# Self-attention of one perceiver layer in 64x64 matmul blocks, with densely laid out queries

## The chip, the cores and the metric

The kernel runs on one core of a Trainium2 chip. The core has a matmul engine (TensorE, in the profile PE, its weight loads PEld), a vector engine (VectorE, DVE), an activation engine (ScalarE, ACT), a general engine (GpSimd, POOL) and a queue engine that issues most of the transfers (SyncE, SP). Each engine works through its own instructions in order and waits on semaphores for the others. SBUF is the working memory of 128 partitions; matmuls write to PSUM, 128 partitions of eight banks, a bank being 512 float32 values wide. The metric is the device time of one execution in microseconds (us), as the median of several runs.

## The reference

One layer of a perceiver: cross-attention of 8 x 64 tokens on 8 long contexts, self-attention of 512 tokens in batches of 64, a gated feed-forward network. The change is in the self-attention alone:

```python
q = jnp.einsum('bsd,hpd->bhsp', x, q_w) + q_b      # b 8, s 64, h 16 heads, p 64
k = jnp.einsum('bsd,hpd->bhsp', x, k_w) + k_b
v = jnp.einsum('bsd,hpd->bhsp', x, v_w) + v_b
scores = jnp.einsum('bhqp,bhkp->bhqk', q, k) / jnp.sqrt(jnp.float32(P))
attn = jax.nn.softmax(scores, axis=2)              # over the queries
ctx = jnp.einsum('bhqk,bhkp->bqhp', attn, v)
out = concat @ l_w.T + l_b
```

Every product here is between blocks of 64: 64 queries, 64 keys, 64 elements of a head. The softmax runs over the queries, so a key's row of scores holds what is summed.

## The kernel before

All work is written out by hand, engine by engine, with counting semaphores between the engines; there is no scheduler. About the first 784 us are the cross-attention (a loop over the batches). What follows is straight code. The 512 tokens are four tiles `i` of 128 tokens, and a tile holds two batches, `e` = 0 and 1, in its two halves of 64. The 16 heads are eight pairs `t` of two heads, whose 64 elements each lie in the lower and upper 64 partitions.

Projections of the self-attention (`projection`, list `PROJ`): for the first two token tiles four products for `v`, then eight for `q` and eight for `k`, each into one of four PSUM banks in turn; then the scores of tiles 0 and 1; then the same 20 products for the last two token tiles. Between the `q` projections stand transposes of weights for later (`wt_after`: four transposes into a PSUM bank, ScalarE copies them at reduced precision in `wt_split_hi`, VectorE writes what is left over in `wt_split_lo`). A projection waits until the bank of the projection four earlier has been evacuated (`p_act` counts ScalarE, `p_dve` VectorE).

Queries: `q2` holds for each pair of heads and each batch a block of 128 columns, the first head's 64 queries in the lower 64 partitions and the first 64 columns, the second head's in the upper partitions and the last 64 columns, zeros elsewhere. GpSimd clears the zero half ahead (`q2_zeroed`, two memsets). ScalarE evacuates the lower half of each `q` projection (L590), VectorE the upper half (L901). `k` is evacuated whole by ScalarE (L594), `v` by VectorE (L895).

Scores (`self_scores`, L1264): per pair of heads and batch one matmul of 64 weight columns (the keys) with all 128 rows and 128 columns of `q2`, thanks to the zeros both heads at once. The output halves by `e` lie in the lower and upper partitions. Softmax: VectorE takes the maximum and subtracts it (`soft_shift`, L861, L865), ScalarE exponentiates (`soft_exp`, L580), VectorE sums and divides (`soft_norm`, L870 to L874).

Value products (`self_heads`, L1277): per pair and batch one matmul of 64 rows (the keys of the batch), 128 weight columns (the values of both heads) and 128 columns (the probabilities of both heads). Of its 128x128 output only two 64x64 quarters are wanted, head by head. So the evacuation picks these quarters: for each tile 4 banks x 2 halves = 8 pieces of 64 partitions x 256 on ScalarE (`heads2_hi`, L604, a copy at reduced precision) and as many on VectorE (`heads2_lo`, L882, what is left over). Then `project_self` multiplies a tile's heads by the output weights (L967, 24 matmuls), VectorE adds the result to the residual (`add_y`, L823), makes the layer norm of each tile (`ln_first`, `ln_last`, L646 to L658), and the feed-forward network follows.

The order on TensorE at the end: value products of 0 and 1, scores of 2 and 3, `project_self` of 0 and 1, value products of 2 and 3, `project_self` of 2, transposes, `project_self` of 3. VectorE has in its order: `heads2_lo` of 0 and 1, `soft_shift` of 2 and 3, `soft_norm` of 2 and 3, `add_y` of 0 and 1, `heads2_lo` of 2, layer norm of 0 and 1, `heads2_lo` of 3.

Of the kernel before, what the change touches and what calls it, by code (L numbers as in the profile page):

```python
# [12 lines left out]
P = 128  # L13
# [4 lines left out]
def perceiver_layer(nc, x, ctx, WQ, WK, WV, WO, bO, q_w, q_b, k_w, k_b, v_w, v_b, l_w, l_b,  # L18
# [121 lines left out]
    q2 = sb("q2", [P, NT, NB, P], at=q2_at)  # L140
# [17 lines left out]
    with ExitStack() as es:  # L158
# [4 lines left out]
        HEAD_BANKS = [(2, 3, 0, 1), (4, 5, 6, 7), (0, 1, 6, 7), (2, 3, 4, 5)]  # L163
        SELF_BANK = [4, 6, 0, 2]
        HEAD_ORDER = (0, 2, 1, 3)
        Y_BANK = [[0, 1, 2, 3], [4, 5, 6, 7], [4, 5, 6, 7]]

        def sem(name):
# [7 lines left out]
        ident_zeroed, ident_ready, pads_zeroed, qbd_zeroed, q2_zeroed = (  # L176
            sem("ident_zeroed"), sem("ident_ready"), sem("pads_zeroed"), sem("qbd_zeroed"), sem("q2_zeroed"))
# [35 lines left out]
        def dve_done(u):  # L213

            return sum(kind in "vq" for kind, _, _ in PROJ[:u + 1])
# [110 lines left out]
        def _(pool):  # L326
# [55 lines left out]
            pool.wait_ge(y_filled, NI)  # L382
            for half in range(2):
                lo, hi = half * DH, half * DH + DH
                if half:
                    pool.wait_ge(q2_zeroed, 1)
                else:
                    pool.wait_ge(hp_ready, NI)
                pool.memset(q2[lo:hi, :, :, DH - lo:P - lo], 0.0).then_inc(q2_zeroed, 1)

            pool.wait_ge(q2_zeroed, 2)
# [6 lines left out]
        def _(act):  # L398
# [183 lines left out]
            act.wait_ge(q2_zeroed, 2)  # L582
            for u, (kind, h, t) in enumerate(PROJ):
# [801 lines left out]
```

## Time and profile before

| what | us |
|---|---|
| median of 3 runs (lowest, highest) | 917.06 (916.78, 918.88) |
| profiled execution, its time | 918.22 |
| profiled execution, its span | 916.0 |
| TensorE busy in it | 889.8 (97%) |
| VectorE busy | 522.4 (57%) |
| ScalarE busy | 441.4 (48%) |
| GpSimd busy | 126.6 (14%) |

The span runs from the first to the last instruction; all times in rows are from its start. A row of the timeline gives start, duration, engine, line, operation, output<-inputs and how many instructions were merged; in brackets how long the engine had idled before, and who released it. A float32 matmul leaves two records on TensorE (and two weight loads), a matmul in the reduced type fp32r one.

### The profile page before, as it was taken

To read this page: it belongs to the slowest core of one execution; us is meant where nothing else is said; L and a number is where in the kernel's file an instruction comes from. 1 tells how busy PE (TensorE), PEld (TensorE's weight loads), DVE (VectorE), ACT (ScalarE), POOL (GpSimd) and SP (SyncE) were. 2 spreads that over 40 slices of the span, in tenths; PEclk is the share of its full clock that TensorE was granted. 3 is DMA by queue.
4 is the path that set the end of the run, shared out by engine and by line. 5 is a ranking of instruction groups with operands and counts; after the bars stand their busy time and mean duration, and the time that the engine had idled before them with its cause. 6 is when DMAs were issued, how large, how long until landed. Compare 5 with 4: busy or idle time off the path is not lost.

```text
span 916.0 us, 16004 instructions
## 1 busy us (share of the span) xinstructions
PE 889.8 (97%) x5978; PEld 832.3 (91%) x5978; DVE 522.4 (57%) x1068; ACT 441.4 (48%) x999; POOL 126.6 (14%) x51
## 2 busy tenths in 40 slices
PE   6999999999999999999999999999999999999878
PEld 5899999999999999999999999999999998888778
DVE  6655555555555555565556555555555555678875
ACT  5544544444444544454445444554454444555542
POOL 6600030002200130004000400040000002370000
PEclk9999999999999999999999999999999999999999
DMA  7200010002000100010001000010004001040000
GB/s 244 74 1 1 1 72 1 1 1 73 0 0 0 72 0 0 0 72 0 0 0 68 3 0 0 10 61 0 0 0 138 1 1 47 21 154 1 2 1 24
DMA packets 14193, 26.17 MB, mean 29 GB/s; under 512 B 2760, under 2 KB 12240, under 8 KB 13136
## 3 DMA queue, kind: packets, MB, share of 16 engines
q1 hardware_dynamic: 11504, 25.18, 7.9%
q10 hardware_dynamic: 2656, 0.53, 0.3%
q8 instruction: 23, 0.38, 0.2%
q14 instruction: 10, 0.08, 0.0%
HBM read 25.18 MB, written 0.52 MB: 28 GB/s over the span
## 4 chain that ended last, share of the span: by engine, by line
PE 91%; DVE 6%; ACT 2%; issue 1%; DMA 0%; ACTq 0%; DVEq 0%
PE ps L1047 31%; PE ps L1140 21%; PE ps L1142 11%; PE ps L1032 10%; PE ps L967 6%; PE ps L1038 3%; PE ps L1062 3%; PE ps L1022 2%; PE ps L1055 2%; DVE heads L882 1%; PE ps L1342 1%; DVE xn L658 1%; DVE fp L814 1%; DMA xs<-in_x_dram 0%; PE ps L1161 0%
## 5 line engine op out<-in xcount | busy, mean ns | idle before, releaser
L1047 PE MATMUL ps<-ctxT,qp 128*128 128x400 f32 (+1 forms) x1536 | 333.9, 358 | 0.2
L1140 PE MATMUL ps<-ctxs,probsT 128*128 (+2 forms) x832 | 309.5, 409 | 0.0
L1047 PEld LDWEIGHTS ps<-ctxT,qp 128*128 128x128 f32 x1536 | 264.1, 189 | 4.8 <-DVE ctxT L700 1.9
L1142 PE MATMUL ps<-ctxs,probsT 128*128 (+2 forms) x832 | 231.9, 279 | 0.0
L707 DVE TENSOR_TENSOR probsT<-ps,probsT 128x512 fp32r<-128x512 f32 (+1 forms) x256 | 150.2, 587 | 126.5 <-ACT probsT L457 125.4
L1140 PEld LDWEIGHTS ps<-ctxs,probsT 128*128 128x128 f32 (+1 forms) x832 | 156.6, 188 | 29.2
L457 ACT ACTIVATE probsT<-ps 128x512 fp32r<-128x512 f32 (+1 forms) x256 | 131.9, 516 | 86.9 <-PE ps L1032 86.0
L1142 PEld LDWEIGHTS ps<-ctxs,probsT 128*128 128x128 f32 (+1 forms) x832 | 157.4, 189 | 0.0
L1032 PE MATMUL ps<-ident,probs 128*128 128x128 f32 (+1 forms) x832 | 132.8, 273 | 2.1 <-issue 1.2
L1032 PEld LDWEIGHTS ps<-ident,probs 128*128 128x128 f32 (+1 forms) x832 | 102.1, 140 | 11.9 <-issue 1.8
L467 ACT ACTIVATE probs<-ps,negmax 128x1200 f32<-128x1200 f32 x64 | 80.8, 1262 | 61.2 <-DVE negmax L728 61.2
L352 POOL CAST ctxs<-raw 128x3072 f32 (+3 forms) x16 | 25.2, 1575 | 516.6 <-PE ps L1142 501.3
L721 DVE TENSOR_REDUCE rowmax<-ps 128x1 f32<-128x1200 f32 x64 | 89.5, 1398 | 2.2 <-PE ps L1047 2.2
L733 DVE TENSOR_TENSOR rowsum<-expsum 128x1 f32<-128x1 f32 x64 | 15.7, 245 | 112.7 <-ACT probs L469 112.6
L741 DVE SCALAR_TENSOR_TENSOR o_sb<-ps,rinv,o_lo 128x256 f32<-128x256 f32 x64 | 31.0, 484 | 78.9 <-ACT o_lo L476 78.9
L476 ACT ACTIVATE o_lo<-ps,rinv 128x256 f32<-128x256 f32 x64 | 30.4, 475 | 80.2 <-PE ps L1142 79.5
L357 POOL TENSOR_TENSOR ctxs<-raw,ctxs 128x3072 f32 (+3 forms) x16 | 60.3, 3771 | 2.5 <-POOL ctxs L352 1.1
L481 ACT ACTIVATE oT<-ps 128x256 f32<-128x256 f32 x64 | 24.7, 386 | 64.4 <-PE ps L1055 64.4
L700 DVE TENSOR_TENSOR ctxT<-ps,ctxT 128x512 fp32r<-128x512 f32 (+1 forms) x64 | 35.7, 572 | 26.5 <-ACT ctxT L451 26.2
L485 ACT ACTIVATE headsT<-ps 64x64 f32 (+1 forms) x64 | 13.9, 217 | 73.3 <-PE ps L1062 73.3
L451 ACT ACTIVATE ctxT<-ps 128x512 fp32r<-128x512 f32 (+1 forms) x64 | 32.1, 506 | 31.1 <-PE ps L1022 30.3
L1062 PE MATMUL ps<-oT,WVs 128*128 128x128 f32 x256 | 38.9, 274 | 0.4 <-ACT oT L481 0.4
(101 smaller groups left out, 912.7 us busy)
## 6 DMA issues: line engine op xcount, KB each, us to landing
raw<-in_ctx_dram SPq DMA_DIRECT2D x8, 1536.0 KB
WKs<-in_L_xattn_WK_dram SPq DMA_DIRECT2D x4, 256.0 KB, 5.6
WQs<-in_L_xattn_WQ_dram SPq DMA_DIRECT2D x4, 256.0 KB, 6.5
WVs<-in_L_xattn_WV_dram SPq DMA_DIRECT2D x1, 1024.0 KB, 11.9
nat<-in_L_attn_q_w_dram SPq DMA_DIRECT2D x1, 1024.0 KB, 5.6
nat<-in_L_attn_k_w_dram SPq DMA_DIRECT2D x1, 1024.0 KB, 8.2
nat<-in_L_attn_v_w_dram SPq DMA_DIRECT2D x1, 1024.0 KB, 10.5
WOs<-in_L_xattn_WO_dram SPq DMA_DIRECT2D x1, 1024.0 KB, 5.2
```

The lines of the kernel that those rows point to most:

```text
L357: pool.tensor_tensor(ctxs[0:rows, b % 2, j0:j1, 1, :], raw[0:rows, j0:j1, :], ctxs[0:rows, b % 2, j0:j1, 0, :].bitcast(F32), ALU.subtract) ...
L457: act.activation(probsT[0:rows, 0, j0:j1, :].rearrange("p j n -> p (j n)"), ps[0:rows, ring_bank(i), 0:(j1 - j0) * P], ACT.Copy).then_inc( ...
L467: act.activation(probs[:, par, 0:CL].rearrange("p (c n) -> p c n", c=NC - 1), ps[:, SC:SC + NC - 1, 0:CW], ACT.Exp, bias=negmax[:, par:par ...
L700: dve.tensor_tensor(ctxT[:, 1, :, j0 * P:j0 * P + w], src, ctxT[:, 0, :, j0 * P:j0 * P + w].bitcast(F32), ALU.subtract).then_inc(ring_free ...
L707: dve.tensor_tensor(probsT[0:rows, 1, j0:j1, :].rearrange("p j n -> p (j n)"), ps[0:rows, ring_bank(i), 0:(j1 - j0) * P], probsT[0:rows, 0 ...
L721: dve.tensor_reduce(rowmax[:, par, 0:1], ps[:, SC:SC + NC - 1, 0:CW], AX.XY, ALU.max)
L967: ins = pe.matmul(out, left(a, k), right(c, k), start=(k == 0 and a + c == 0), stop=(k == n - 1 and a == 1))
L1032: ins = pe.transpose(ps[0:r, ring_bank(i), c:c + P], probs[:, t % 2, j * P:j * P + r], ident[:])
L1047: ins = pe.matmul(ps[:, SC + n, 0:w], qp[:, a, k, :], ctxT[:, c, k, n * CW:n * CW + w], start=(r == 0), stop=(r == len(order) - 1))
L1062: ins = pe.matmul(ps[:, MISC, 0:P], WVs[:, k, t * P:(t + 1) * P], oT[:, k, :], start=(k == 0), stop=(k == KD - 1))
L1140: pe.matmul(ps[:, ACC, :], probsT[0:r, 0, j, :], ctxs[0:r, b % 2, j, :, :].rearrange("p a d -> p (a d)"), start=(j == 0), stop=False)
L1142: ins = pe.matmul(ps[:, ACC, 0:D], probsT[0:r, 1, j, :], ctxs[0:r, b % 2, j, 0, :], start=False, stop=(j == NJ - 1))
```

## The change

Scores and value products are now matmuls of 64 rows, 64 weight columns and 64 columns, one for each head, pair and batch: four per pair `t` instead of two, placed by their partitions in the four quarters of the array, in the order (0,0), (1,1), (0,1), (1,0) of batch half `e` and head of the pair `a`. Rows of different halves write to different PSUM banks. `q2` becomes dense, without zeros: GpSimd's memsets go, and ScalarE evacuates each `q` whole, 128 partitions x 256. The value products write nothing that isn't wanted, so a tile's output is two full banks, evacuated in two pieces of 128 x 512 on each engine. The probabilities are laid out by head of the pair, then pair. With fewer banks needed for the value products, the order on TensorE changes at the end: the scores of 2 wait for nothing, `project_self(0)` starts after the scores of 3, and three waits are dropped or split.

```diff
-    q2 = sb("q2", [P, NT, NB, P], at=q2_at)
+    q2 = sb("q2", [P, NT, TOK], at=q2_at)
...
-        HEAD_BANKS = [(2, 3, 0, 1), (4, 5, 6, 7), (0, 1, 6, 7), (2, 3, 4, 5)]
+        HEAD_BANKS = [(2, 3), (6, 7), (6, 7), (2, 3)]
...
-        def heads2_piece(i, c, half, part):
-
-            b, t0, lo = 2 * i + c // 2, (c % 2) * 4, half * DH
-            return (heads2[lo:lo + DH, part, t0:t0 + 4, b * SQ:(b + 1) * SQ],
-                    ps[lo:lo + DH, HEAD_BANKS[i][c], :].rearrange("p (t n) -> p t n", n=P)[:, :, lo:lo + DH])
+        def heads2_dest(i, e, part):
+
+            return heads2[:, part, :, (2 * i + e) * SQ:(2 * i + e + 1) * SQ]
+
+        def heads2_bank(i, e):
+            return ps[:, HEAD_BANKS[i][e], :].rearrange("p (t n) -> p t n", n=SQ)
...
-                pool.memset(q2[lo:hi, :, :, DH - lo:P - lo], 0.0).then_inc(q2_zeroed, 1)
...
-                    act.activation(q2[0:DH, t, 4 * h:4 * h + 4, 0:DH],
-                                   ps[0:DH, proj_bank(u), 0:HT].rearrange("p (b q) -> p b q", q=SQ),
-                                   ACT.Identity, bias=qb_col[0:DH, t:t + 1]).then_inc(p_act, 1)
+                    act.activation(q2[:, t, h * HT:(h + 1) * HT], ps[:, proj_bank(u), 0:HT], ACT.Identity,
+                                   bias=qb_col[:, t:t + 1]).then_inc(p_act, 1)
...
             def heads2_hi(i):
-                for n, c in enumerate(HEAD_ORDER):
-                    act.wait_ge(c_filled, 4 * i + n + 1)
-                    for half in range(2):
-                        dst, src = heads2_piece(i, c, half, 0)
-                        ins = act.activation(dst, src, ACT.Copy)
-                    ins.then_inc(c_hi, 1)
+                for e in range(2):
+                    act.wait_ge(c_filled, 2 * i + e + 1)
+                    act.activation(heads2_dest(i, e, 0), heads2_bank(i, e), ACT.Copy).then_inc(c_hi, 1)
...
             def heads2_lo(i):
-                for n, c in enumerate(HEAD_ORDER):
-                    dve.wait_ge(c_hi, 4 * i + n + 1)
-                    for half in range(2):
-                        dst, src = heads2_piece(i, c, half, 1)
-                        ins = dve.tensor_tensor(dst, src, heads2_piece(i, c, half, 0)[0].bitcast(F32), ALU.subtract)
-                    ins.then_inc(c_ready, 1)
+                for e in range(2):
+                    dve.wait_ge(c_hi, 2 * i + e + 1)
+                    dve.tensor_tensor(heads2_dest(i, e, 1), heads2_bank(i, e), heads2_dest(i, e, 0).bitcast(F32),
+                                      ALU.subtract).then_inc(c_ready, 1)
...
-                if kind == "q":
-                    if h == 0 and n == 0:
-                        dve.wait_ge(q2_zeroed, 2)
-                    dve.wait_ge(p_filled, u + 1)
-                    dve.tensor_scalar(q2[DH:P, n, 4 * h:4 * h + 4, DH:P],
-                                      ps[DH:P, proj_bank(u), 0:HT].rearrange("p (b q) -> p b q", q=SQ),
-                                      qb_col[DH:P, n:n + 1], None, ALU.add).then_inc(p_dve, 1)
...
-                    for e in range(2):
-                        lo = e * SQ
-                        ins = pe.matmul(ps[lo:lo + SQ, bank, (t % 4) * P:(t % 4 + 1) * P],
-                                        kT2[:, t, i * P + lo:i * P + lo + SQ], q2[:, t, 2 * i + e, :],
+                    for e, a in ((0, 0), (1, 1), (0, 1), (1, 0)):
+                        lo, d0, tok = e * SQ, a * DH, i * P + e * SQ
+                        ins = pe.matmul(ps[lo:lo + SQ, SELF_BANK[i] + a, t * SQ:(t + 1) * SQ],
+                                        kT2[d0:d0 + DH, t, tok:tok + SQ], q2[d0:d0 + DH, t, tok:tok + SQ],
                                         start=True, stop=True)
...
-                    for e in range(2):
-                        lo = e * SQ
-                        ins = pe.matmul(ps[:, HEAD_BANKS[i][2 * e + t // 4], (t % 4) * P:(t % 4 + 1) * P],
-                                        v2[lo:lo + SQ, i, t * P:(t + 1) * P],
-                                        att[lo:lo + SQ, i % 2, 2 * t:2 * t + 2, :].rearrange("p h q -> p (h q)"),
-                                        start=True, stop=True)
-                        if t % 4 == 3:
+                    for e, a in ((0, 0), (1, 1), (0, 1), (1, 0)):
+                        lo, d0 = e * SQ, a * DH
+                        ins = pe.matmul(ps[d0:d0 + DH, HEAD_BANKS[i][e], t * SQ:(t + 1) * SQ],
+                                        v2[lo:lo + SQ, i, t * P + d0:t * P + d0 + DH],
+                                        att[lo:lo + SQ, i % 2, a * NT + t, :], start=True, stop=True)
+                        if t == NT - 1 and a != e:
                             ins.then_inc(c_filled, 1)
...
             self_heads(1)
+            self_scores(2)
+            pe.wait_ge(c_ready, 2)
+            self_scores(3)
+            project_self(0)
             pe.wait_ge(c_ready, 4)
-            self_scores(2)
-            self_scores(3)
-            pe.wait_ge(c_ready, 8)
-            project_self(0)
             project_self(1)
-            pe.wait_ge(s_shifted, 3)
             self_heads(2)
             pe.wait_ge(s_shifted, 4)
-            pe.wait_ge(x_ready, NI + 2)
             self_heads(3)
-            pe.wait_ge(c_ready, 12)
+            pe.wait_ge(c_ready, 6)
             project_self(2)
```

On TensorE, from the value products of tile 0 to the projection of tile 2, the program before reads (`heads_110` is `heads2`, `wp_96` the output weights, `v_108` `v2`; the semaphores in brackets are waited for):

```order
L1277 MATMUL ps<-att,v_108 128x128 [waits att_ready,wt_ready]
L1277 MATMUL ps<-att,v_108 128x128 x15
L1264 MATMUL ps<-q_106,kT_107 64x128 [waits c_ready]
L1264 MATMUL ps<-q_106,kT_107 64x128 x31
L967 MATMUL ps<-wp_96,heads_110 128x256 [waits c_ready]
L967 MATMUL ps<-wp_96,heads_110 128x256 x47
L1277 MATMUL ps<-att,v_108 128x128 [waits att_ready,s_shifted]
L1277 MATMUL ps<-att,v_108 128x128 x15
L1277 MATMUL ps<-att,v_108 128x128 [waits att_ready,x_ready,s_shifted]
L1277 MATMUL ps<-att,v_108 128x128 x15
L967 MATMUL ps<-wp_96,heads_110 128x256 [waits c_ready]
```

At the same place the changed program reads (L1253 are the value products, L1240 the scores, L944 the projection):

```order
L1253 MATMUL ps<-att,v_108 64x64 [waits att_ready,wt_ready]
L1253 MATMUL ps<-att,v_108 64x64 x31
L1240 MATMUL ps<-q_106,kT_107 64x64 x32
L1240 MATMUL ps<-q_106,kT_107 64x64 [waits c_ready]
L1240 MATMUL ps<-q_106,kT_107 64x64 x31
L944 MATMUL ps<-wp_96,heads_110 128x256 x24
L944 MATMUL ps<-wp_96,heads_110 128x256 [waits c_ready]
L944 MATMUL ps<-wp_96,heads_110 128x256 x23
L1253 MATMUL ps<-att,v_108 64x64 [waits att_ready]
L1253 MATMUL ps<-att,v_108 64x64 x31
L1253 MATMUL ps<-att,v_108 64x64 [waits att_ready,s_shifted]
L944 MATMUL ps<-wp_96,heads_110 128x256 [waits c_ready]
```

Twice as many matmuls of a quarter of the size stand there, and the wait for `c_ready` has moved from before the scores of 2 to before those of 3.

On VectorE, in the `q` steps of the second half, the program before has an evacuation of half of `q` (L901) between the weight splits (L814) and the first `soft_norm` (L870 to L874):

```order
L901 TENSOR_SCALAR q_106<-ps,qb_col 64x4x64
L814 TENSOR_TENSOR fp_104<-ps,fp_104 128x512
L870 TENSOR_REDUCE colsum<-att 128x16
L872 RECIPROCAL colinv<-colsum 128x16
L874 TENSOR_TENSOR att<-att,colinv 128x1024
L901 TENSOR_SCALAR q_106<-ps,qb_col 64x4x64
L814 TENSOR_TENSOR fp_104<-ps,fp_104 128x512
L901 TENSOR_SCALAR q_106<-ps,qb_col 64x4x64
```

In the changed program VectorE has there (L800 the splits, L856 to L860 `soft_norm`, L866 `heads2_lo`):

```order
L800 TENSOR_TENSOR fp_104<-ps,fp_104 128x512
L856 TENSOR_REDUCE colsum<-att 128x16
L858 RECIPROCAL colinv<-colsum 128x16
L860 TENSOR_TENSOR att<-att,colinv 128x1024
L800 TENSOR_TENSOR fp_104<-ps,fp_104 128x512 x2
L800 TENSOR_TENSOR fp_105<-ps,fp_105 128x512 x3
L856 TENSOR_REDUCE colsum<-att 128x16
L858 RECIPROCAL colinv<-colsum 128x16
L860 TENSOR_TENSOR att<-att,colinv 128x1024
L866 TENSOR_TENSOR heads_110<-ps,heads_110 128x8x64 x4
```

The evacuations of `q` are gone from VectorE, and `heads2_lo` of tiles 0 and 1 are four instructions where there were 16.

## Rows read from the trace of the kernel before

**Rows 1.** Page, part 4: shares of the chain that ended last, by engine.

```profile
PE 91%; DVE 6%; ACT 2%; issue 1%; DMA 0%; ACTq 0%; DVEq 0%
```

**Rows 2.** Busy time by stretch: length, each engine's busy us (instructions), granted clock, transfers.

```profile
851.70:857.30 5.60, 3.84 (x64) 3.68 (x64) 3.38 (x8) 4.15 (x11) 0.00 (x0) 1.00 0.01 3
...
867.00:875.20 8.20, 4.12 (x65) 3.79 (x64) 7.94 (x15) 4.38 (x10) 0.00 (x0) 1.00 0.00 0
875.20:881.40 6.20, 3.58 (x28) 3.34 (x28) 5.78 (x18) 4.04 (x11) 0.00 (x0) 0.99 0.01 3
881.40:884.60 3.20, 3.15 (x14) 3.15 (x15) 1.79 (x5) 0.20 (x1) 0.00 (x0) 0.50 0.00 0
```

**Rows 3.** Timeline of TensorE: project_self of tiles 2 and 3.

```profile
875.25 3.14 PE L967 MATMUL ps<-wp,heads 128*128 128x256 f32 x24 [1.33 <-DVE heads L882]
...
881.45 4.57 PE L967 MATMUL ps<-wp,heads 128*128 128x256 f32 x24 [2.63 <-DVE heads L882]
```

**Rows 4.** Timeline and groups of TensorE: matmuls by shape (rows*weight columns, then rows x columns).

```profile
770.81 0.60 PE L1062 MATMUL ps<-oT,WVs 128*128 128x128 f32 x4
...
824.67 3.71 PE L1264 MATMUL ps<-q,kT 128*64 128x128 f32 x64
...
851.80 3.84 PE L1277 MATMUL ps<-att,v 64*128 64x128 f32 x64 [0.66 <-ACT kT L594]
...
119.03 0.28 PE L1022 MATMUL ps<-ident,raw 65*128 65x65 f32 x2
...
L1264 PEld LDWEIGHTS ps<-q,kT 128*64 128x64 f32 x64 | 3.5, 137 | 1.9 <-DVE heads L882 1.9
```

**Rows 5.** Timeline from 803 to 812 us: GpSimd's memsets, VectorE's xn, TensorE behind it.

```profile
803.30 0.41 DVE L658 TENSOR_SCALAR xn<-xs,meanvar,rstd 128x256 f32<-128x256 f32 x1
...
804.27 7.12 POOL L389 MEMSET q<- 64x4096 f32 x2 [6.12 <-PE ps L967]
...
806.01 1.93 DVE L658 TENSOR_SCALAR xn<-xs,meanvar,rstd 128x256 f32<-128x256 f32 x1
...
808.00 0.44 PE L975 MATMUL ps<-ident,xn 128*128 128x128 f32 x2 [0.81 <-DVE xn L658]
```

**Rows 6.** Timeline from 838 to 852 us: projections of q and k, and their evacuations.

```profile
838.42 0.96 PE L967 MATMUL ps<-xnT,wp 128*128 128x256 f32 x6
...
841.88 0.96 PE L967 MATMUL ps<-xnT,wp 128*128 128x256 f32 x6
...
843.01 0.49 DVE L901 TENSOR_SCALAR q<-ps,qb_col 64x256 f32<-64x256 f32 x1
...
847.30 3.85 PE L967 MATMUL ps<-xnT,wp 128*128 128x256 f32 x30 [0.27 <-DVE q L901]
...
851.18 0.47 ACT L594 ACTIVATE kT<-ps,kb_col 128x256 f32<-128x256 f32 x1 [0.24 <-PE ps L967]
```

**Rows 7.** Groups from 840 us on: busy us, mean ns of one, idle before.

```profile
L882 DVE TENSOR_TENSOR heads<-ps,heads 64x256 fp32r<-64x256 f32 x32 | 13.5, 422 | 3.2 <-ACT heads L604 2.5
L604 ACT ACTIVATE heads<-ps 64x256 fp32r<-64x256 f32 x32 | 12.1, 379 | 3.2 <-PE ps L1277 2.7
...
L814 DVE TENSOR_TENSOR fp<-ps,fp 128x512 fp32r<-128x512 f32 x6 | 4.1, 690 | 0.2
...
L542 ACT ACTIVATE fp<-ps 128x512 fp32r<-128x512 f32 x5 | 3.0, 601 | 0.0
```

**Rows 8.** Timeline of VectorE: first soft_shift of 2, last of soft_norm(3), add_y, layer norm.

```profile
860.88 1.22 DVE L861 TENSOR_REDUCE colmax<-ps 128x16 f32<-128x1024 f32 x1
...
869.87 1.23 DVE L874 TENSOR_TENSOR att<-att,colinv 128x1024 f32<-128x1024 f32 x1
...
871.02 0.75 DVE L823 TENSOR_TENSOR xs<-ps,xs 128x256 f32<-128x256 f32 x2
...
875.23 0.43 DVE L646 BATCH_NORM_STATS2 stats<-xs 128x6 f32<-128x256 f32 x1
...
877.43 0.41 DVE L658 TENSOR_SCALAR xn<-xs,meanvar,rstd 128x256 f32<-128x256 f32 x1
```

More of the change, by code:

```diff
@@ L175, in perceiver_layer @@
             sem("raw_loaded"), sem("rows_loaded"), sem("wo_loaded"), sem("nat_loaded"), sem("f_loaded"))
-        ident_zeroed, ident_ready, pads_zeroed, qbd_zeroed, q2_zeroed = (
-            sem("ident_zeroed"), sem("ident_ready"), sem("pads_zeroed"), sem("qbd_zeroed"), sem("q2_zeroed"))
+        ident_zeroed, ident_ready, pads_zeroed, qbd_zeroed = (
+            sem("ident_zeroed"), sem("ident_ready"), sem("pads_zeroed"), sem("qbd_zeroed"))
         ln_stats, ln_mv, ln_veps, ln_std, ln_rstd, ln_done = (
@@ L213, in dve_done @@
         def dve_done(u):
-            return sum(kind in "vq" for kind, _, _ in PROJ[:u + 1])
+            return sum(kind == "v" for kind, _, _ in PROJ[:u + 1])
         def act_done(u):
@@ L380, in _ @@
                                    headsP[0][:, :, i * P:(i + 1) * P].bitcast(F32), ALU.subtract).then_inc(hp_ready, 1)
-            pool.wait_ge(y_filled, NI)
-            for half in range(2):
[L384 to L388, printed above, removed]
-                pool.memset(q2[lo:hi, :, :, DH - lo:P - lo], 0.0).then_inc(q2_zeroed, 1)
-            pool.wait_ge(q2_zeroed, 2)
             pool.wait_ge(f_loaded, 48)
@@ L580, in soft_exp @@
                 act.activation(att[:, i % 2, :, :], att[:, i % 2, :, :], ACT.Exp, scale=SCALE).then_inc(s_exp, 1)
-            act.wait_ge(q2_zeroed, 2)
+            act.wait_ge(y_filled, NI)
             for u, (kind, h, t) in enumerate(PROJ):
@@ L858, in soft_shift @@
                 bank = SELF_BANK[i]
-                sc = ps[:, bank:bank + 2, :].rearrange("p c (h q) -> p (c h) q", q=SQ)
+                sc = ps[:, bank:bank + 2, :].rearrange("p a (t q) -> p (a t) q", q=SQ)
                 dve.wait_ge(s_filled, i + 1)
@@ L863, in soft_shift @@
                 if i >= 2:
-                    dve.wait_ge(c_filled, 4 * (i - 1))
+                    dve.wait_ge(c_filled, 2 * (i - 1))
                 dve.tensor_tensor(att[:, i % 2, :, :], sc, colmax[:, i % 2, :].unsqueeze(2).broadcast_to([P, 2 * NT, SQ]),
@@ L877, in heads2_lo @@
             def heads2_lo(i):
-                for n, c in enumerate(HEAD_ORDER):
-                    dve.wait_ge(c_hi, 4 * i + n + 1)
-                    for half in range(2):
-                        dst, src = heads2_piece(i, c, half, 1)
-                        ins = dve.tensor_tensor(dst, src, heads2_piece(i, c, half, 0)[0].bitcast(F32), ALU.subtract)
-                    ins.then_inc(c_ready, 1)
+                for e in range(2):
+                    dve.wait_ge(c_hi, 2 * i + e + 1)
+                    dve.tensor_tensor(heads2_dest(i, e, 1), heads2_bank(i, e), heads2_dest(i, e, 0).bitcast(F32),
+                                      ALU.subtract).then_inc(c_ready, 1)
             dve.wait_ge(vb_loaded, 16)
@@ L1220, in projection @@
                 if u >= 4:
-                    if PROJ[u - 4][0] in "vq":
+                    if PROJ[u - 4][0] == "v":
                         pe.wait_ge(p_dve, dve_done(u - 4))
-                    if PROJ[u - 4][0] in "qk":
+                    else:
                         pe.wait_ge(p_act, act_done(u - 4))
@@ L1258, in self_scores @@
                 for t in range(NT):
-                    bank = SELF_BANK[i] + t // 4
                     if i == 0 and t == NT - 1:
                         pe.wait_ge(p_act, act_done(len(PROJ) // 2 - 1))
-                    for e in range(2):
-                        lo = e * SQ
-                        ins = pe.matmul(ps[lo:lo + SQ, bank, (t % 4) * P:(t % 4 + 1) * P],
-                                        kT2[:, t, i * P + lo:i * P + lo + SQ], q2[:, t, 2 * i + e, :],
+                    for e, a in ((0, 0), (1, 1), (0, 1), (1, 0)):
+                        lo, d0, tok = e * SQ, a * DH, i * P + e * SQ
+                        ins = pe.matmul(ps[lo:lo + SQ, SELF_BANK[i] + a, t * SQ:(t + 1) * SQ],
+                                        kT2[d0:d0 + DH, t, tok:tok + SQ], q2[d0:d0 + DH, t, tok:tok + SQ],
                                         start=True, stop=True)
@@ L1316, in _ @@
             transpose_xn(2, 1)
-            pe.wait_ge(c_ready, 16)
+            pe.wait_ge(c_ready, 8)
             project_self(3)
```

1 line of the change is left out of this document (removed).

## The prediction

> **What bounds the kernel now.** I read the whole-kernel chain first, then the busy time by stretch, then the timeline of the last 130 us. TensorE holds 91% of the chain that ended last [rows 1], and up to about 784 us the change touches nothing, so only the self-attention part can move. There the stretches differ [rows 2]. From 867.0 to 875.2 us TensorE is busy 4.12 of 8.20 us and from 875.2 to 881.4 us 3.58 of 6.20, while VectorE is busy 7.94 and 5.78: VectorE sets the pace. From 851.7 to 857.3 us it is the hand-over of head pieces, ScalarE (4.15) and then VectorE. TensorE's longest waits there are for VectorE's `heads2_lo`, 1.33 and 2.63 us before the last two projections [rows 3]. The reader should carry away that the 91% of the whole span says nothing about this stage.
>
> **The matmuls.** A float32 matmul here leaves two records (32 instructions, 64 rows). An untiled one of 128 columns takes 110 ns a record: four in 0.60 us, less the 0.27 us that one lasts, over three. The scores (two column halves of the array) and the value products (two row halves) take (3.71-0.27)/63 = 55 ns and 57 ns a record [rows 4]. So two halves run at once, each at its own 110 ns. In the new form a group (one `i`) has 64 records of 64 columns in 64x64 blocks. Half the columns should take half, 55 ns in its block; no row has this shape, but two 65-column records are done in 0.28 us [rows 4], so nothing large is fixed in them. Call a group's time c. Four blocks at once: 64/4 x 55 ns = 0.88 us. Two at once: 1.8. One at a time: 3.5. Before, a group took 1.86 to 1.92. I take c = 1.0 (0.88 and some filling), because both rows show parts of the array running beside each other without loss, and keep 0.9 and 3.5 as the ends.
>
> One rule speaks against this. The 64 weight loads of the scores take 3.5 us, 137 ns each, 53 ns apart [rows 4]; both column halves use all the rows, each half's records are 110 ns apart, so loads for one half run during matmuls of the other. The Trainium skill, "TensorE: Matmul & The Clock Gate", Part 3, says that a weight load overlaps matmuls in flight only when the row group differs. By that rule blocks that share rows would take turns at load and matmul, which gives about the one-at-a-time c; the trace disagrees with it already, so I give it little.
>
> **Term 1, the memset: -0.95 us.** POOL clears `q2` in two memsets, 804.27 to 811.39 us. VectorE's `xn` L658 starts at 806.01 inside the first and lasts 1.93 us, where the same shape lasts 0.41 a little earlier [rows 5]. TensorE waits 0.81 us for it (808.00). Without the memset `xn` ends near 806.43, and the last transposes follow the others at about 807.05, 0.95 us sooner; the chain behind (ScalarE, VectorE, third and fourth `v` projection) moves with them. If something else holds `xn`, the term is 0. POOL's next work waits for its load anyway.
>
> **Term 2, scores of the first half: -1.7 us.** Nothing hides them: projections stand before and behind. 3.71 us becomes 2c = 2.0.
>
> **Term 3, queries of the second half: -1.7 us.** There VectorE evacuates half of each `q` (0.49 us), splits a weight tile (0.69) and does `soft_norm(0)`, and falls behind TensorE. Between 838.42 and 841.88 us a `q` projection with its transposes takes 1.15 us (three steps); two more and two `k` projections of 0.72 (30 records, five of them, in 3.85) put the fourth `k` projection at 841.88+2.30+1.44 = 845.62, and the row has it at 847.30 [rows 6]. With `q` on ScalarE alone the wait goes: ScalarE's 0.47 + 0.60 us per step fit in 1.15, and it already evacuates `k` at the full width in 0.47, so the full width costs it nothing more. VectorE then has 0.69 per 1.15 plus 2.7 once; its backlog stays within the four banks of weight tiles (a weight tile's transposes wait for the split four tiles back). In the first half TensorE never waited for VectorE's `q`, so nothing is gained.
>
> **Term 4, value products to last projection: -8.5 us.** Before, from the first value product (851.80) to `project_self(3)` (881.45) it is 29.65 us [rows 3, 4]. `heads2_hi` and `heads2_lo` were 32 pieces each of 64x256: 12.1 and 13.5 us [rows 7]. Now they are 8 each of 128x512, for which the nearest rows (same columns, PSUM to SBUF) have 0.60 on ScalarE and 0.69 on VectorE: 5.5 us on VectorE. New chain, from the first value product at 0: heads(0) stands at 1.3 (c and a record's 0.27), ScalarE's first piece at 1.9, VectorE's four pieces at 4.7. `soft_shift` and `soft_norm` of 2 and 3 take 860.88 to 871.10 = 10.2 us without a gap [rows 8] and end at 14.9; two `add_y` 0.75: 15.65; `heads2_lo(2)` 1.4: 17.05; the layer norm of two tiles 875.23 to 877.84 = 2.6: 19.65; `heads2_lo(3)` 1.4: 21.05; `project_self(3)` starts at 21.1. 29.65-21.1 = 8.5. TensorE's own work is under that: four groups and two projections of 2.9 us end near 10.2, then it waits for `soft_norm(2)` until about 12.4. The scores of 2 no longer wait for `heads2_lo(0)`, and `project_self(0)` goes between; the two waits dropped in front of heads(2) and heads(3) change nothing, as `att_ready` comes later there.
>
> **The clock: 0.** From 881.4 to 884.6 us the granted clock is 0.50 (1.2 GHz), after a stretch with TensorE busy 3.58 of 6.20 us and a wait of 2.63 us [rows 2, 3]; 24 matmuls took 4.57 us instead of 3.14. In the new order TensorE still idles about 2.2, 1.7 and 1.0 us between 10 and 17, so I keep one such stretch: no term, but 1.4 us either way in the range (gone, or a second one).
>
> **Sum.** 0.95+1.7+1.7+8.5 = 12.85. The profiled execution's 918.22 us (span 916.0) would be 905.4; it lies 1.2 us above the median of the runs, 917.06, from which I forecast **904.3 us**.
>
> **Rivals.**
> - *Two blocks at a time* (c = 1.8, either because blocks that share rows or columns take turns, or because TensorE can't issue 64 loads and 64 matmuls in 1 us; no row shows a rate above one pair per 55 ns). Term 2 is -0.1; in term 4 `heads2_lo(1)` ends at 5.9 instead of 4.7, so -7.3. Sum 10.05: **907.0 us**. For it: no row has four blocks. Against: only that the pairs lose nothing. The Trainium skill, "TensorE: Matmul & The Clock Gate", Part 1, gives a floor of about 25 ns from matmul start to start; by it c would be 1.6 and the time about 906.1, and no run here shows it yet.
> - *The change doesn't pack at all* (c = 3.5). Term 2 is +3.3. Value products, scores, projections and value products now fill TensorE (six groups, 21.0, two projections 5.8, one 2.9, waits 0.3), `project_self(3)` starts at 30.0, term 4 is +0.4; terms 1 and 3 stay, and the half-clock stretch goes (-1.4). Sum -0.35: about **916.7**, within 0.3%.
> - *Slower*: each record pays its load and its matmul in turn, 53+55 = 108 ns, c = 6.9. Against the case before, 3.4 more in two groups of term 2 and six of term 4, +27: about **944 us**. It decides from c = 3.9 (61 ns a record) up. Against it: the loads of [rows 4] that run beside matmuls.
> - *The wide pieces cost more than their rows* (writes in eight strips of 64): at 1.0 us instead of 0.69, eight on the chain, 2.5 us of term 4 go: **907**, inside the range.
>
> **How the numbers follow.** Four at once 0.55 (902.9 to 905.7 by the clock), two at once or bound by issue 0.27 (905.5 to 908.5), dear pieces 0.06, no packing 0.08, slower 0.04. Range 901.5 to 909.5: it leaves out the last two and the edges. 0.3% is 2.75 us, about what a measurement can tell from no change. Faster 0.89, same 0.07, slower 0.04.
>
> **What would show it.** Right: score and value groups of 64 records in about 1.0 us each; `xn` at 0.41; no wait of TensorE for VectorE between 834 and 850; 8 `heads2_lo` rows near 0.69; VectorE without a gap from `heads2_lo(0)` to `heads2_lo(3)`; about 21 us from the first value product to `project_self(3)`. Wrong: records 28 ns apart or more; ScalarE becoming late in the `q` steps; a second stretch at half clock.

## The result and the profile after

The changed kernel takes **903.67 us** (median of 4 runs, 902.78 to 904.92) against 917.97 (4 runs, 916.78 to 920.13; the 917.06 in the table of before is the median of the first three): ratio 0.9843, 95% interval 0.9819 to 0.9867, so 1.6% faster and clear of no change. The profiled execution took 903.82 us (span 901.7), 14.4 us less than that of before. The forecast was 904.3.

Page, part 4, shares of the chain that ended last, which answers to [rows 1]:

```profile
PE 95%; DVE 3%; ACT 1%; issue 1%; DMA 0%; DVEq 0%
```

Busy time by stretch, columns as in [rows 2]: value products and scores, heads of 2 and 3, project_self(2), project_self(3):

```profile
847.40:852.90 5.50, 4.40 (x256) 4.12 (x256) 3.59 (x5) 2.07 (x4) 0.00 (x0) 1.00 0.01 3
859.30:863.80 4.50, 2.32 (x128) 2.08 (x128) 4.43 (x8) 1.08 (x2) 0.00 (x0) 0.97 0.01 4
863.80:868.40 4.60, 4.56 (x26) 4.56 (x27) 3.49 (x12) 1.38 (x4) 0.00 (x0) 0.66 0.03 5
868.50:871.60 3.10, 3.10 (x28) 3.10 (x27) 1.79 (x5) 0.80 (x2) 0.00 (x0) 1.00 0.00 0
```

The groups of [rows 7]:

```profile
L866 DVE TENSOR_TENSOR heads<-ps,heads 128x512 fp32r<-128x512 f32 x8 | 5.0, 683 | 3.5 <-ACT heads L591 3.5
L591 ACT ACTIVATE heads<-ps 128x512 fp32r<-128x512 f32 x8 | 4.2, 596 | 2.7 <-PE ps L1253 2.7
```

Timeline, the places of [rows 3 to 6] and [rows 8]:

```profile
806.01 0.41 DVE L644 TENSOR_SCALAR xn<-xs,meanvar,rstd 128x256 f32<-128x256 f32 x1
...
810.31 0.87 PE L944 MATMUL ps<-xnT,wp 128*128 128x256 f32 x6
...
818.51 5.95 DVE L804 TENSOR_TENSOR xs<-xs,lb_row 128x256 f32<-128x256 f32 x4
...
823.64 2.09 PE L1240 MATMUL ps<-q,kT 64*64 64x64 f32 x128
...
831.25 0.88 PE L944 MATMUL ps<-xnT,wp 128*128 128x256 f32 x6
...
847.48 2.10 PE L1253 MATMUL ps<-att,v 64*64 64x64 f32 x128 [0.66 <-ACT kT L583]
...
849.31 2.48 DVE L866 TENSOR_TENSOR heads<-ps,heads 128x512 fp32r<-128x512 f32 x4 [3.48 <-ACT heads L591]
...
851.97 1.03 PE L1240 MATMUL ps<-q,kT 64*64 64x64 f32 x51 [0.87 <-issue]
...
860.70 1.23 DVE L860 TENSOR_TENSOR att<-att,colinv 128x1024 f32<-128x1024 f32 x1
...
862.51 1.28 DVE L866 TENSOR_TENSOR heads<-ps,heads 128x512 fp32r<-128x512 f32 x2
...
863.84 4.50 PE L944 MATMUL ps<-wp,heads 128*128 128x256 f32 x24 [0.61 <-DVE heads L866]
...
866.22 1.28 DVE L866 TENSOR_TENSOR heads<-ps,heads 128x512 fp32r<-128x512 f32 x2
...
868.54 3.12 PE L944 MATMUL ps<-wp,heads 128*128 128x256 f32 x24
...
871.49 3.04 PE L944 MATMUL ps<-xnT,fp 128*128 128x256 f32 x24
```

The reader should see five things. `xn` is back at 0.41 us and the first `q` projection follows at 810.31. Two groups of scores take 2.09 us where they took 3.71 [rows 4]: (2.09-0.22)/127 = 14.7 ns a record, so c = 0.94 us. From the first value product to `project_self(3)` it is 868.54-847.48 = 21.06 us; it was 29.65. The stretch at half clock that lay on `project_self(3)` [rows 2, 3] now lies on `project_self(2)`, 4.50 us at a granted clock of 0.66 on average, and `project_self(3)` runs in 3.12. And two rows were not foreseen: TensorE stands still for 0.87 us in the scores of tile 3 with "issue" as the reason, and four `add_bias` on VectorE take 5.95 us.

### The profile page after: what moved, and what is told of

It reads as the page before. It is cut to its first block, busy times and chain, and to the rows that moved or that the text cites. A ratio compares the mean times of both kernels' runs of the same rounds, so it can differ in the third digit from the quotient of the medians.

```text
span 901.7 us, 16430 instructions
## 1 busy us (share of the span) xinstructions
PE 882.9 (98%) x6234; PEld 826.8 (92%) x6234; DVE 509.1 (56%) x1028; ACT 433.6 (48%) x975; POOL 119.2 (13%) x49
## 4 chain that ended last, share of the span: by engine, by line
PE 95%; DVE 3%; ACT 1%; issue 1%; DMA 0%; DVEq 0%
PE ps L1024 31%; PE ps L1117 21%; PE ps L1119 11%; PE ps L1009 10%; PE ps L944 8%; PE ps L1015 3%; PE ps L1039 3%; PE ps L999 2%; PE ps L1032 2%; PE ps L1138 1%; PE ps L1315 1%; ACT wp L532 0%; DVE heads L866 0%; PE ps L952 0%; DVE xn L667 0%
```

## Experiments

All are edits of the changed kernel. The part ahead of 806 us shifts by up to 2.3 us from run to run, so stages are measured from a start of their own. Where no ratio is given the kernel was executed once, and what is read is the stage in its profile, not the time.

**The memset put back.**

```diff
+            pool.wait_ge(y_filled, NI)
+            for half in range(2):
...
+                pool.memset(spare[half * DH:half * DH + DH, :, :], 0.0).then_inc(spare_zeroed, 1)
```

> The changed kernel with two memsets of the old size (64x4096 each) put back on GpSimd at the old place, into memory that nothing uses. My theory (term 1: the memset held VectorE's xn): the xn that starts at 806.01 us lasts 1.9 us again instead of 0.41, the first q projection starts at about 811.35 instead of 810.31, and everything behind it is 1.0 us later: span 902.7. Rival (the 1.0 us came from something else, for instance the dropped wait of ScalarE): xn at 0.41, first q projection at 810.3, span 901.7.

Timeline:

```profile
804.13 7.12 POOL L390 MEMSET spare<- 64x4096 f32 x2 [6.12 <-PE ps L955]
...
805.86 1.93 DVE L655 TENSOR_SCALAR xn<-xs,meanvar,rstd 128x256 f32<-128x256 f32 x1
...
811.20 0.87 PE L955 MATMUL ps<-xnT,wp 128*128 128x256 f32 x6
```

From `xn` to the first `q` projection it is 5.34 us, against 4.30 in the changed kernel: 1.04 more. The span is 902.7, 1.0 more. Term 1 is the memset.

**VectorE's half of `q` put back.**

```diff
+                if kind == "q":
+                    dve.wait_ge(p_filled, u + 1)
+                    dve.tensor_scalar(q2[DH:P, n, h * HT:(h + 1) * HT], ps[DH:P, proj_bank(u), 0:HT],
+                                      qb_col[DH:P, n:n + 1], None, ALU.add).then_inc(p_dve, 1)
```

> The changed kernel with VectorE evacuating the upper 64 partitions of every q again, into the dense layout. My theory (term 3: VectorE fell behind in the second half): the first q projection of the second half to the first value product takes about 17.9 us instead of 16.2 and TensorE again waits for VectorE's q or split there; the first half is unchanged within 0.1 us; span 903.4. Rival (VectorE's half is hidden and the 1.7 us came from elsewhere): 16.2 us and span 901.7.

Timeline of TensorE, second half:

```profile
832.06 0.88 PE L948 MATMUL ps<-xnT,wp 128*128 128x256 f32 x6
...
841.71 0.98 PE L948 MATMUL ps<-xnT,wp 128*128 128x256 f32 x6 [0.27 <-DVE q L883]
...
849.97 2.10 PE L1257 MATMUL ps<-att,v 64*64 64x64 f32 x128 [0.66 <-ACT kT L583]
```

849.97-832.06 = 17.91 us; in the changed kernel 847.48-831.25 = 16.23. The waits for VectorE's `q` are back, and they cost 1.68 us: term 3. The span is 904.2, 0.8 above the expectation, but those 0.8 us lie ahead of 806 us, in code that is the same in both.

**Narrow pieces.**

```diff
-                    act.activation(heads2_dest(i, e, 0), heads2_bank(i, e), ACT.Copy).then_inc(c_hi, 1)
+                    for c in range(2):
+                        for half in range(2):
+                            dst, src = heads2_piece(i, e, half, c, 0)
+                            ins = act.activation(dst, src, ACT.Copy)
+                    ins.then_inc(c_hi, 1)
```

(and the same for `heads2_lo`)

> The changed kernel with heads evacuated in 32 pieces of 64x256 per engine as before, in place of 8 of 128x512; matmuls stay in 64x64 blocks. My theory (term 4 is the evacuation, the matmuls there are hidden): pieces at 0.42 us on VectorE and 0.38 on ScalarE, VectorE's chain is 8 us longer, project_self(3) starts about 29 us after the first value product instead of 21.1, span about 909.7 (908.7 to 910.7 by where the stretch at half clock falls). Rival (the gain there came from the four blocks and the new order on TensorE): project_self(3) at 23 or less, span under 904.

Timeline of TensorE and VectorE:

```profile
848.14 2.10 PE L1265 MATMUL ps<-att,v 64*64 64x64 f32 x128 [0.66 <-ACT kT L588]
...
850.92 7.01 DVE L878 TENSOR_TENSOR heads<-ps,heads 64x256 fp32r<-64x256 f32 x16 [4.43 <-ACT heads L599]
...
869.08 3.49 DVE L878 TENSOR_TENSOR heads<-ps,heads 64x256 fp32r<-64x256 f32 x8 [0.23 <-ACT heads L599]
...
876.01 3.49 DVE L878 TENSOR_TENSOR heads<-ps,heads 64x256 fp32r<-64x256 f32 x8 [0.80 <-ACT heads L599]
...
879.56 3.14 PE L956 MATMUL ps<-wp,heads 128*128 128x256 f32 x24 [1.91 <-DVE heads L878]
```

`project_self(3)` starts 31.42 us after the first value product, 10.4 more than in the changed kernel, and the span is 912.8; both are more than expected. VectorE's pieces cost 7.01+3.49+3.49 = 13.99 us instead of 2.48+1.28+1.28 = 5.04, which is 8.95: with four blocks at once and the new order left in, the narrow pieces alone take back all of term 4. The rest, which I had not expected, is mostly waiting for ScalarE, and not the width of the pieces: VectorE's first piece starts 2.78 us after the first value product instead of 1.83, because a piece is now released with three others (before the change it was with one), and it waits 0.23 and 0.80 us later on. These sum to more than 10.4, since the 21.06 of the changed kernel holds 1.0 us of half clock that isn't on VectorE's chain (see the filler run). TensorE was at half clock in several places here (granted clock of the whole execution 0.993), which may be part of the 0.23.

**Other orders of the blocks.** Blocks are (e, a): in the scores e picks the half of the output, a that of the rows.

```diff
+                if i == 0:
+                    for e, a in ((0, 0), (1, 1), (0, 1), (1, 0)):
+                        for t in range(NT):
+                            ins = pe.matmul(*one(t, e, a), start=True, stop=True)
+                if i == 1:
+                    for pair in (((0, 0), (1, 1)), ((0, 1), (1, 0))):
```

> The changed kernel with the 32 matmuls of a group in other orders, the same work. Scores of tile 0: all 8 of one block, then the next block; of tile 1: in pairs of blocks that share neither rows nor columns; of tile 2: pairs that share the rows; of tile 3: pairs that share the columns. Value products of tile 0 and 1: the four blocks in two other rotations. My theory (TensorE starts matmuls in program order and a block is busy for 55 ns per record): tile 0 takes 3.5 us (6.9 if the load isn't hidden within one block), tiles 1 to 3 1.8 us each whichever pair, value products 1.05 as now; behind the scores of tile 0 and 1 everything is 3.2 us later (span about 904.9), those of 2 and 3 are hidden. Rival A (TensorE reaches over the queue to idle blocks): all groups 1.05. Rival B (a load runs beside matmuls only where the rows differ): the pairs that share rows take 3.5 us, the others 1.8.

Groups of the scores of tiles 0 to 3 (L1244, L1249, L1254, L1259) and of the value products of 0 and 1 (L1275, L1280):

```profile
L1244 PE MATMUL ps<-q,kT 64*64 64x64 f32 x64 | 3.4, 221 | 0.7 <-ACT kT L583 0.7
...
L1259 PE MATMUL ps<-q,kT 64*64 64x64 f32 x64 | 2.3, 222 | 0.1
...
L1249 PE MATMUL ps<-q,kT 64*64 64x64 f32 x64 | 1.9, 221 | 0.0
L1254 PE MATMUL ps<-q,kT 64*64 64x64 f32 x64 | 1.9, 220 | 0.0
...
L1275 PE MATMUL ps<-att,v 64*64 64x64 f32 x64 | 1.2, 221 | 0.7 <-ACT kT L583 0.7
L1280 PE MATMUL ps<-att,v 64*64 64x64 f32 x64 | 1.1, 218 | 0.0
```

Timeline of TensorE, the change from tile 0 to tile 1 of the scores:

```profile
827.26 0.27 PE L1249 MATMUL ps<-q,kT 64*64 64x64 f32 x2
...
827.42 0.22 PE L1244 MATMUL ps<-q,kT 64*64 64x64 f32 x1
```

One block at a time takes 3.4 us, two at once 1.9 whether they share rows, columns or neither (the 2.3 holds a pause of 0.24 us marked "issue"), and any rotation of four 1.1 to 1.2, each with a record's 0.22 at the end. TensorE starts matmuls nearly in program order: where one tile follows another a few records of the next start early (from 827.26 us, while the last one of tile 0 starts at 827.42), but it reaches no further ahead. So what stands next to each other must lie in different blocks. Rival A, which has it reach over a whole group, falls. So does rival B, the rule of the Trainium skill, "TensorE: Matmul & The Clock Gate", Part 3 (a weight load overlaps matmuls in flight only where the row group differs): pairs in the same rows cost as little as the others, and even within one block 64 loads and 64 matmuls take 3.4 us together. From the first value product to `project_self(3)` it was 20.07 us here, at a clock of 1.00 throughout, although the scores of tiles 2 and 3 ran only two blocks at once: their speed is hidden there. The span is 904.2, expected 904.9.

**The long run.**

```diff
-                for t in range(NT):
+                for n in range(NT if i else 8 * NT):
+                    t = n % NT
```

> The changed kernel with the scores of tile 0 computed eight times over, into the same place, so that 512 records of 64 columns in 64x64 blocks stand in one row without a wait. In the changed kernel TensorE stands still for 0.87 us in the scores of tile 3 with nothing that released it. My theory: that is instructions arriving late, and a run this long shows it again and again: 512 records at 14.6 ns would be 7.5 us, with a stall of 0.6 to 1.0 us every 130 to 260 records 9 to 11 us, and the mean price of a record rises to about 20 ns. Rival (the stall belongs to the wait for c_ready in front of the scores of tile 3): no stall in the long run, 7.5 us. Span 901.7 plus 6.5 or plus 8 to 10.

Timeline of TensorE:

```profile
825.83 3.70 PE L1241 MATMUL ps<-q,kT 64*64 64x64 f32 x235
830.41 2.09 PE L1241 MATMUL ps<-q,kT 64*64 64x64 f32 x128 [0.88 <-issue]
834.13 2.09 PE L1241 MATMUL ps<-q,kT 64*64 64x64 f32 x128 [1.64 <-issue]
837.59 1.50 PE L1241 MATMUL ps<-q,kT 64*64 64x64 f32 x85 [1.36 <-issue]
```

Transfers from 826 to 839.2 us:

```profile
q8 instruction: 4, 0.07, 2.1%
```

576 records (512 of tile 0 and the 64 of tile 1) take 13.2 us, more than either expectation. There is no wait for `c_ready` in this stretch, so that rival falls. The span is 914.6; 1.5 us of it are a half-clock stretch on `project_heads(2)`, ahead of this stage. The pauses come every 128 records with their 128 loads, that is every 256 instructions, 3.72 and 3.46 us apart, and in that time four packets of the instruction queue came in (16 KB each). No run changes how instructions are fetched: that TensorE waits for these packets is read from the period and their number. The Trainium skill, "Runtime: NRT & Kernel Launch", section "Instruction fetch mechanics", says that instructions are refilled in blocks of 256 by the sequencer's own queue and that this is mostly hidden. The period agrees; that it is hidden doesn't hold at this rate: a block is used up in 1.9 us and the next one arrives every 3.5 to 3.7. In a long run a record therefore costs 27 to 29 ns, what two blocks at once cost. The changed kernel gets 14.7 ns because its bursts are short: 128 records at 823.64 us without a pause. The 256 from 847.48 us on, with one pause, take 5.45 us up to the next projection, 21 ns each.

**Filler against the half clock.**

```diff
             self_heads(2)
+            fill(7)
             pe.wait_ge(s_shifted, 4)
             self_heads(3)
+            fill(3)
             pe.wait_ge(c_ready, 6)
```

> The changed kernel with ten matmuls of the identity (128 columns, result unused, into a bank that is free) in two of TensorE's waits for VectorE: seven behind the value products of tile 2, three behind those of tile 3, so that TensorE isn't idle ahead of project_self(2). My theory (VectorE's chain ends 20.0 us after the first value product, and the half-clock stretch on project_self(2), 4.50 us instead of 3.1, adds 1.0 to it in the changed kernel): granted clock 1.00 there, project_self(2) 3.1 us, project_self(3) 20.1 us after the first value product instead of 21.06; 1.0 us off the time, 902.7. Rival (the clock doesn't depend on these idle times, or the filler delays the value products of tile 3): 4.5 us again, no gain or 0.5 us lost.

Timeline of TensorE:

```profile
847.70 2.10 PE L1253 MATMUL ps<-att,v 64*64 64x64 f32 x128 [0.66 <-ACT kT L583]
...
864.16 3.12 PE L944 MATMUL ps<-wp,heads 128*128 128x256 f32 x24
...
867.78 3.14 PE L944 MATMUL ps<-wp,heads 128*128 128x256 f32 x24
```

`project_self(2)` runs at full clock in 3.12 us, and `project_self(3)` starts 20.08 us after the first value product (847.70) instead of 21.06: VectorE's chain is 20.1 long, and the half clock added 1.0. The time is 903.15 us, ratio 0.9848 (0.9825 to 0.9872): by the times no difference from the changed kernel can be told. One run of the changed kernel went at full clock without filler too (902.78 us, granted clock 1.000; the other three 0.998), and one of the four with filler did not (906.89 us, 0.996).

That the filler is what brought the full clock isn't shown. In the run below with `add_bias` moved, TensorE stands still in the same three places without filler (0.63, 1.61 and 0.61 us; in the changed kernel 0.36, 1.61 and 0.61), and `project_self(2)` takes 3.13 us at full clock (granted clock 1.000). What the half clock costs is shown; what decides whether it comes in an execution is open.

**Reordered evacuation.** VectorE and ScalarE take the heads of tiles 2 and 3 ahead of the layer norm.

```diff
-            add_y(1, 0)
-            add_y(1, 1)
             heads2_lo(2)
+            add_y(1, 0)
+            add_y(1, 1)
+            heads2_lo(3)
             ln_first(2, 0)
...
-            heads2_lo(3)
```

> The changed kernel with VectorE and ScalarE evacuating the heads of tiles 2 and 3 ahead of the layer norm of tiles 0 and 1 (heads2_lo(2) ahead of add_y, heads2_lo(3) ahead of ln_first), and the transposes of xn in the middle of project_self(3). My theory (VectorE's chain to the last projection is what bounds it): project_self(2) starts 15.6 us after the first value product instead of 16.4, project_self(3) right behind it at about 18.7, the first gate projection of the feed-forward about 22.2 us after the first value product at full clock (24.0 in the changed kernel); 1 to 2 us off the time, 901.7 to 902.7, by whether project_self(2) falls into a stretch at half clock. Rival (what was moved back binds there instead: the transposes wait for xn): gate projection at 23.5 or later, under 0.5 us gained.

Timeline of TensorE:

```profile
797.48 4.62 PE L945 MATMUL ps<-WOp,headsP 128*128 128x256 f32 x24
...
849.50 2.10 PE L1254 MATMUL ps<-att,v 64*64 64x64 f32 x128 [0.66 <-ACT kT L583]
...
865.20 3.14 PE L945 MATMUL ps<-wp,heads 128*128 128x256 f32 x24
...
871.64 3.14 PE L945 MATMUL ps<-xnT,fp 128*128 128x256 f32 x24
```

The first gate projection stands 22.14 us after the first value product; it was 24.01 (871.49-847.48), and 23.06 in the run with filler at full clock. So VectorE's order was worth 0.9 us and the clock 1.0: `project_self(2)` no longer follows a wait, and it runs at full clock, though it did so in other runs behind a wait too. The whole took 902.44 us, ratio 0.9826 (0.9811 to 0.9841), an interval that overlaps with the changed kernel's. In this execution a half-clock stretch fell on `project_heads(2)`, in code that no kernel here changes (4.62 us; 3.08 in the changed kernel's).

> The reorder of the run before together with seven filler matmuls behind the value products of tile 2. My theory: both gains, project_self(2) at full clock in 3.1 us, first gate projection 22.2 us after the first value product, 1.9 us off the time of the changed kernel: about 901.8, ratio to the kernel before about 0.982. Rival: the filler brings nothing beyond the reorder (same time as that within 0.3 us).

Both edits together: first gate projection 22.23 us after the first value product, 902.49 us (expected 901.8), ratio 0.9835 (0.9821 to 0.9849). The filler brings nothing beyond the reorder, as its rival had it.

**The old order on TensorE.**

```diff
+            pe.wait_ge(c_ready, 2)
             self_scores(2)
-            pe.wait_ge(c_ready, 2)
             self_scores(3)
+            pe.wait_ge(c_ready, 4)
             project_self(0)
-            pe.wait_ge(c_ready, 4)
```

> The changed kernel with the waits on TensorE in the old order: c_ready of tile 0 ahead of the scores of tile 2, and c_ready of tile 1 ahead of project_self(0). My theory (VectorE's chain decides and project_self(0) is hidden): the scores of tile 2 start about 1.25 us later, VectorE reaches colmax of tile 2 at most 0.2 us later, project_self(3) still 20.0 to 21.2 us after the first value product, by the clock; no change in the time within 0.3 us. Rival (the new order carries part of the gain): 1 us or more later.

Timeline of TensorE:

```profile
849.17 2.09 PE L1253 MATMUL ps<-att,v 64*64 64x64 f32 x128 [0.66 <-ACT kT L583]
852.35 2.25 PE L1240 MATMUL ps<-q,kT 64*64 64x64 f32 x128 [1.08 <-DVE heads L866]
...
869.49 3.14 PE L944 MATMUL ps<-wp,heads 128*128 128x256 f32 x24
```

The scores of tile 2 start 3.18 us after the first value product instead of 1.88, VectorE reaches their `colmax` 4.47 us after it instead of 4.23, and `project_self(3)` starts 20.32 us after it at full clock, 0.24 above the run with filler. The new order is worth 0.24 us. The time of this one execution, 904.77 us, is 1.1 above the changed kernel's median, where at most 0.3 was expected. It can't decide: a half-clock stretch fell on `project_heads(2)`, ahead of this stage (4.60 us instead of 3.08), and none on `project_self(2)`.

**`add_bias` ahead of the casts.**

```diff
-                if kind == "k" and h == 0 and n % 2 == 0:
-                    add_bias(1, lb_row, n // 2)
+                if kind == "v" and h == 0 and n == 3:
+                    for m in range(NI):
+                        add_bias(1, lb_row, m)
```

> The changed kernel with the four add_bias of VectorE ahead of GpSimd's integer casts (right behind the evacuation of the fourth v) in place of beside them. My theory (GpSimd's cast keeps VectorE out while it runs, both reading and writing SBUF alone): the four last 0.41 us each, 1.65 in all, where two of them last 1.9 and 3.5 us in the changed kernel; the time stays (they were hidden), span 901.7 or 900.7 by the clock. Rival (they are slow for another reason, such as their place in the queue): 4 to 6 us again, and TensorE waits for the weight split behind them.

Timeline of VectorE and GpSimd:

```profile
811.86 1.42 DVE L804 TENSOR_TENSOR xs<-xs,lb_row 128x256 f32<-128x256 f32 x4
...
813.57 12.22 POOL L384 TENSOR_SCALAR fint<-fint 128x1536 f32<-128x1536 int32 x3 [14.67 <-DMA fint<-in_L_ffn_w_down_dram]
```

Timeline of TensorE, `project_self(2)`:

```profile
864.58 3.13 PE L945 MATMUL ps<-wp,heads 128*128 128x256 f32 x24 [0.61 <-DVE heads L866]
```

1.42 us instead of 5.95, so the casts were the cause. The span stays (901.5): the part ahead of 805 us is 0.7 longer here, and `project_self(3)` starts 20.07 us after the first value product at full clock instead of 21.06.

**Scores first.** The reorder, with the scores of tile 2 ahead of the value products.

```diff
+            self_scores(2)
             self_heads(0)
             pe.wait_ge(wt_ready, WT_N)
             self_heads(1)
-            self_scores(2)
```

> The reorder once more, with the scores of tile 2 ahead of the value products of tiles 0 and 1, and VectorE's soft_shift(2) ahead of heads2_lo(0). My theory (VectorE's chain begins with what it first gets; it waited 3.5 us there, of which 1.9 behind the first value product): VectorE starts 1.3 us behind the first of these matmuls instead of 1.85, the first gate projection 21.6 us behind it instead of 22.15; 0.5 us off the reorder, about 901.9, ratio to the kernel before about 0.982. Rival (ScalarE's exponential or the missing instructions then hold the chain): 22.1 or more, nothing gained.

Timeline of TensorE:

```profile
847.55 1.16 PE L1241 MATMUL ps<-q,kT 64*64 64x64 f32 x64 [0.66 <-ACT kT L583]
...
869.32 3.14 PE L945 MATMUL ps<-xnT,fp 128*128 128x256 f32 x24
```

The first gate projection stands 21.77 us behind the first of these matmuls, 0.4 less than with the reorder alone, a little under the expected 0.55. The time is 903.02 us where 901.9 was expected, ratio 0.9833 (0.9819 to 0.9846): not to be told from the reorder, nor from the changed kernel.

## Why the prediction was right, and where it was off

By its own steps, from the profiles:

| step | predicted, us | measured, us |
|---|---|---|
| term 1, memset | 0.95 | 1.04 (put back: 1.0 of span) |
| term 2, scores of the first half | 1.7 | 1.62 (3.71 to 2.09) |
| term 3, queries of the second half | 1.7 | 1.68 (put back) |
| term 4, value products to `project_self(3)` | 8.5 | 8.59 (29.65 to 21.06) |
| clock | 0 | 1.45 (`project_self(3)`: 4.57 to 3.12) |
| sum | 12.85 | 14.38 |

14.38 is the 14.4 us between the two profiled executions. (918.22-12.85-1.16 is 904.2; the forecast of 904.3 has a rounding of 0.1 in it.)

**c** was taken as 1.0 and is 0.94. The two-blocks rival would have shown as 28 ns a record; it is 14.7. The floor of about 25 ns from the Trainium skill, "TensorE: Matmul & The Clock Gate", Part 1, isn't there: four records start within 59 ns in the changed kernel. A limit of that size shows only over runs of several hundred records (27 to 29 ns), and there it comes in pauses.

**Term 4** fits in size, but in part by two errors that cancel. That the evacuation sets it was right: the narrow pieces alone give all of it back, the order on TensorE is worth 0.24 us, and value products at 14.7 ns are hidden in either order. But the chain is 20.1 us long at full clock, not 21.1: from the first value product `heads2_lo(1)` ends at 4.31 (predicted 4.7), `soft_norm(3)` at 14.45 (14.9), `heads2_lo(2)` at 16.31 (17.05), `heads2_lo(3)` at 20.02 (21.05). Four pieces in a row last 2.48 us, 0.62 each and not the 0.69 that one lasts, and the layer norm took 2.43 us, not 2.6. The half clock on `project_self(2)` then added 1.0. So the nearness of 21.06 to 21.1 is luck.

Two readings behind the term were off without harm to it. TensorE's longest waits before were not the two named: the one for `heads2_lo` ahead of the scores of tile 2 lasted 1.70 us, more than the 1.33. And of the two waits said to change nothing, the one ahead of the value products of tile 3 did hold TensorE: at 871.87 us it had waited for `add_y` (L823), not for the softmax. VectorE took the results of these products only from 877.87 us on, 6 us behind their start, so the dropped wait should have been hidden; no run puts it back.

**The clock** is the step that failed: "I keep one such stretch: no term". One stretch was kept, but its place was not thought through. In the profiled execution it moved from `project_self(3)`, behind the end of term 4, to `project_self(2)`, ahead of it, where 0.4 us of its 1.4 are hidden behind VectorE and 1.0 went into term 4. `project_self(3)` got its 1.45 back. The idle times that the paragraph goes by, 2.2, 1.7 and 1.0 us, were 0.36, 1.61 and 0.61, and the runs show that such waits alone don't decide: the stretch can be missing, or lie elsewhere. Over all steps the kernel came out 1.5 us better than the sum, nearly all of it this term, and inside the range. The forecast of 904.3 came nearer to the median, 903.67, than that, and this is luck too: it started from 917.06 for the kernel before, and with the fourth run that median is 917.97, 14.3 us above the changed kernel's. The runs of one kernel differ by 2.1 us (after) and 3.4 us (before) among themselves.

**Of what was to show it**, `xn` at 0.41, the 8 `heads2_lo` at 683 ns, VectorE without a gap from `heads2_lo(0)` on and no wait of TensorE for VectorE between 834 and 850 came true; of the signs of being wrong none came: ScalarE wasn't late in the `q` steps.

## What to carry to other kernels

Small matmuls in blocks of 64x64 pay when neighbours in the program lie in different blocks and the burst is short: here 14.7 ns a record over 128 records and 21 over 256, but 27 to 29 in a run of 512, where instructions seem to arrive too slowly. Before costing a gain in matmuls, look for who evacuates them: most of the gain here is 8 pieces instead of 32 on VectorE. When a stretch at half clock is in the profile, ask on which instruction it will lie after the change; it is worth as much as a term, and it need not fall on the same place in every execution.

## What the hardware showed that was not expected

- TensorE paused 0.9 to 1.6 us every 256 instructions where it used them up in 1.9 us and packets of that many came 3.5 to 3.7 us apart; in the changed kernel one such pause, 0.87 us, lies under VectorE's chain and costs nothing.
- Some VectorE instructions from SBUF to SBUF wait for GpSimd: `add_bias` took 1.9 and 3.5 us instead of 0.41 beside the integer casts (two of four; the other two ran at the change from the second cast to the third), while the splits that read PSUM kept their 0.69 us. It isn't all of them: before the change a `BATCH_NORM_STATS2` between SBUF and SBUF lasted 0.43 us at 804.71, beside the memset, as it does elsewhere. The Trainium skill, "SBUF — State Buffer", section "SBUF: two separate sides", describes such an exclusive hold on a shared port; the traces agree, `xn` beside the memset (1.93 instead of 0.41) with them. In the changed kernel `add_bias` ends 0.4 us before VectorE is needed for the scores. Before, the four ran from 820.18 to 821.83 us, just where one cast followed another, and took 1.65; now VectorE comes to them 1.7 us earlier, in the middle of a cast, and a little more would have shown.
- A stretch at half clock can also fall on code that didn't change: `project_heads(2)` took 4.6 us in the profiles of three runs (the long run, the reorder, the old order) and 3.08 in the others. In those three `project_self(2)` ran at full clock.
